# Query groups of heads two to four in alternating order, keys and values projected one head ahead

### Which function is being tuned?

```python
sx = jnp.einsum('bsh,ndh->bnsd', x, hl_w) + hl_b[None, :, None, :]
pad = sx == 0
q = jnp.einsum('bnsd,neod->bneso', sx, wq)
k = jnp.einsum('bnsd,nod->bnso', sx, wk)
v = jnp.einsum('bnsd,nod->bnso', sx, wv)
scores = jnp.einsum('bnesd,bntd->bnest', q, k) * d ** 0.5 + causal
att = jax.nn.softmax(scores, axis=-1)
qkv = jnp.einsum('bnest,bntd->bnesd', att, v)
qkv = jnp.where(pad[:, :, None], 0.0, qkv)
...
mixed = jnp.einsum('bnsed,bnse->bnsd', out.reshape(b, nh, s, ne, d), gs)
hn = layernorm(mixed + resid, ln_g, ln_b)
...
hx = jnp.where(pm, 0.0, fx @ fc1_w.T + fc1_b)
hx = jax.nn.relu(hx)
hx = jnp.where(pm, 0.0, hx @ fc2_w.T + fc2_b)
hx = layernorm(hx + fx, fnorm_g, fnorm_b)
fg = jax.nn.softmax(fout @ fgate_w.T, axis=-1)
```

### What does the change do?

In heads two to four the groups are taken in the order 8, 1, 7, 2, 6, 3, 5, 4 (7, 0, 6, 1, 5, 2, 4, 3 counted from 0); head one keeps the ascending order. Keys and values of a head are projected during the head before it (those of head one in its first three steps), queries still two steps ahead of their use. For this, the split inputs of the projections and the row copies `sx` and `kept` get 16 buffers in place of 2 and 4; the normalised result `fx` moves into the space of `x_normed`, and the network's output gets a buffer of one group. A position in the order replaces the step number wherever a buffer or a semaphore counts in order of work. The diff is cut to its core; the replacements that are left out are of the same kind.

```diff
@@ -1470,7 +1470,7 @@
 STEPS = HEADS * G
-QBUFS, XBUFS = 3, 4
+QBUFS, XBUFS = 3, 2 * G
@@ -1499,7 +1499,7 @@
         self.rest = sb("rest", [STACK, 2, GW])
-        self.sxs = sb("sxs", [STACK, 2, GW], FP16)
+        self.sxs = sb("sxs", [STACK, XBUFS, GW], FP16)
@@ -1515,8 +1515,8 @@
         self.hn, self.scale = sb("hn", [P, GT, HD]), sb("scale", [P, GT])
-        self.fx = sb("fx", [P, T, D])
-
+        self.fx = core.xn
+        self.hx = sb("hx", [P, GT, D])
@@ -1562,7 +1562,10 @@
     def __init__(self):
-        self.units = [(n, sg, e) for n in range(HEADS) for sg in range(G) for e in range(QS)]
+        turns = [g for i in range(G // 2) for g in (G - 1 - i, i)]
+        self.order = [n * G + (turns[i] if n else i) for n in range(HEADS) for i in range(G)]
+        self.place = {st: p for p, st in enumerate(self.order)}
+        self.units = [(st // G, st % G, e) for st in self.order for e in range(QS)]
@@ -1570,8 +1573,17 @@
 
-        def projection(st):
-            return [("X", st)] + [("Q", st, e) for e in range(QS + 1)] + [("V", st)]
+        def keys(st, gap):
+            return [("X", st)] + [None] * gap + [("Q", st, QS), ("V", st)]
+
+        def queries(p):
+            return [("Q", self.order[p], e) for e in range(QS)] if p < STEPS else []
+
+        keys_in = {0: [2, 3], 1: [4, 5], 2: [6, 7]}
+        for n in range(1, HEADS):
+            for i in range(G):
+                p = 3 + i // 2 if n == 1 else (n - 1) * G + 2 + i // 4 * 2
+                keys_in.setdefault(p, []).append(n * G + i)
@@ -1583,15 +1595,21 @@
 
-        for st in range(2):
-            ev.extend(projection(st))
+        for p in range(2):
+            ev.extend(keys(p, 0) + queries(p))
...
             n, sg, e = self.units[2 * w]
-            if e == 0 and w // 2 + 2 < STEPS:
-                coming += [projection(w // 2 + 2)[0], None, None, None] + projection(w // 2 + 2)[1:]
+            if e == 0:
+                p = w // 2
+                wanted = [keys(st, 3) for st in keys_in.get(p, [])]
+                for piece in wanted[:1] if p < 2 else wanted:
+                    coming += piece
+                coming += queries(p + 2)
+                if p < 2:
+                    coming += wanted[1]
@@ -1607,7 +1625,7 @@
                         ev.append(piece)
-                        projected += piece[0] == "V"
+                        projected += piece[0] == "Q" and piece[2] == QS - 1
@@ -1628,6 +1646,9 @@
             self.rank[x] = seen[x[0]]
+
+        self.needed = [max([self.rank["Q", st, e] for e in range(QS)] +
+                           [self.rank["Q", k, QS] for k in range(st // G * G, st + 1)]) for st in self.order]
@@ -1680,7 +1701,8 @@
                 "S": s["h2_read"], "U": s["hxT_in"], "W": s["fg_read"]}
-    group = lambda g: slice(g * GT, (g + 1) * GT)
+    last_group = lambda g: sch.order[STEPS - G + g] % G
+    group = lambda g: slice(last_group(g) * GT, (last_group(g) + 1) * GT)
@@ -1713,7 +1735,7 @@
                     w = h.wqs[:, head(st), e, :, :] if e < QS else h.wks[:, head(st), :, :]
-                    nc.tensor.matmul(bank[0:STACK, :], w.rearrange("r k o -> r (k o)"), h.sxs[:, st % 2, :],
+                    nc.tensor.matmul(bank[0:STACK, :], w.rearrange("r k o -> r (k o)"), h.sxs[:, st % XBUFS, :],
@@ -1729,7 +1751,7 @@
                     if r == 0 and c == 0:
-                        pe.wait_ge(s["qk_split"], (QS + 1) * (u // QS + 1))
+                        pe.wait_ge(s["qk_split"], sch.needed[u // QS])
@@ -1768,7 +1790,7 @@
                     if j == 0:
-                        pe.wait_ge(s["v_in"], w // 2 + 1)
+                        pe.wait_ge(s["v_in"], sch.order[w // 2] + 1)
@@ -1807,7 +1829,7 @@
                     for r in range(GT):
-                        last = nc.tensor.transpose(bank[:, r * P:(r + 1) * P], h.fx[:, g * GT + r, :], core.ident[:, :])
+                        last = nc.tensor.transpose(bank[:, r * P:(r + 1) * P], h.fx[:, last_group(g) * GT + r, :], core.ident[:, :])
@@ -1926,14 +1948,14 @@
                     st = x[1]
-                    low = h.sxs[2 * HD:STACK, st % 2, :]
+                    low = h.sxs[2 * HD:STACK, st % XBUFS, :]
...
                     lo = 2 * HD if e < QS else HD
-                    dst = h.qT[lo:lo + HD, st % QBUFS, e, :] if e < QS else h.kT[lo:lo + HD, head(st) % 2, cols(st)]
+                    dst = h.qT[lo:lo + HD, sch.place[st] % QBUFS, e, :] if e < QS else h.kT[lo:lo + HD, head(st) % 2, cols(st)]
@@ -1971,7 +1994,7 @@
                         pool.drain()
-                        nc.gpsimd.tensor_tensor(hn, hn, h.sx[:, st % XBUFS, :, :], ALU.add)
+                        nc.gpsimd.tensor_tensor(hn, hn, sx, ALU.add)
@@ -1994,7 +2017,7 @@
                         pool.drain()
-                        nc.gpsimd.tensor_tensor(h.fx[:, tiles(st), head(st) * HD:(head(st) + 1) * HD], hn,
+                        nc.gpsimd.tensor_tensor(h.fx[:, tiles(sch.order[st]), head(st) * HD:(head(st) + 1) * HD], hn,
@@ -2007,7 +2030,7 @@
                     _, g, piece = x
-                    hx, ysum, scale = by_head(core.xn[:, group(g), :]), h.ysum[:, :, :], h.yscale[:, :]
+                    hx, ysum, scale = by_head(h.hx[:, :, :]), h.ysum[:, :, :], h.yscale[:, :]
@@ -2061,7 +2084,7 @@
                     if st >= XBUFS:
-                        dve.wait_ge(s["z_done"], st - XBUFS + 1)
+                        dve.wait_ge(s["z_done"], (head(st) - 1) * G)
@@ -2080,7 +2103,7 @@
                     w = x[1]
-                    st, e = w // 2, w % 2 * 2
+                    st, e, kept = w // 2, w % 2 * 2, h.kept[:, sch.order[w // 2] % XBUFS, :, :]
```

More of the change, by code:

```diff
@@ L1830, in _ @@
                     for r in range(GT):
-                        last = nc.tensor.transpose(bank[:, r * P:(r + 1) * P], core.xn[:, g * GT + r, :],
+                        last = nc.tensor.transpose(bank[:, r * P:(r + 1) * P], h.hx[:, r, :],
                                                    core.ident[:, :])
@@ L1850, in _ @@
                     nc.scalar.activation(h.sx32[:, st % 2, :], ring_bank(x)[0:STACK, :], ACT.Identity, bias=bias)
-                    nc.scalar.activation(h.sxs[:, st % 2, :], ring_bank(x)[0:STACK, :], ACT.Identity,
+                    nc.scalar.activation(h.sxs[:, st % XBUFS, :], ring_bank(x)[0:STACK, :], ACT.Identity,
                                          bias=bias).then_inc(s["sx_high"], 1)
@@ L1855, in _ @@
                     lo = 2 * HD if e < QS else HD
-                    dst = h.qT[0:STACK, st % QBUFS, e, :] if e < QS else h.kT[0:STACK, head(st) % 2, cols(st)]
+                    dst = h.qT[0:STACK, sch.place[st] % QBUFS, e, :] if e < QS else h.kT[0:STACK, head(st) % 2, cols(st)]
                     act.wait_ge(s["qk_sums"], sch.rank[x])
@@ L1953, in _ @@
                     _, st, piece = x
+                    sx = h.sx[:, sch.order[st] % XBUFS, :, :]
                     g, mixed, sums, hn = h.gs[:, st % 2, :, :], h.mixed[:, :, :, :], h.sums[:, :, :], h.hn[:, :, :]
@@ L2093, in _ @@
                     dve.drain()
-                    nc.vector.tensor_tensor(a, a, h.kept[:, st % XBUFS, :, :].unsqueeze(2).broadcast_to([P, GT, 2, HD]),
+                    nc.vector.tensor_tensor(a, a, kept.unsqueeze(2).broadcast_to([P, GT, 2, HD]),
                                             ALU.mult)
@@ L2124, in _ @@
                     dve.drain()
-                    nc.vector.tensor_tensor(hn, hn, h.sx[:, st % XBUFS, :, :], ALU.add)
+                    nc.vector.tensor_tensor(hn, hn, h.sx[:, sch.order[st] % XBUFS, :, :], ALU.add)
                     dve.drain()
@@ L2142, in _ @@
                     dve.drain()
-                    nc.vector.tensor_tensor(h.fx[:, tiles(st), head(st) * HD:(head(st) + 1) * HD], hn,
+                    nc.vector.tensor_tensor(h.fx[:, tiles(sch.order[st]), head(st) * HD:(head(st) + 1) * HD], hn,
                                             rows(h.lnb[:, :], GT), ALU.add).then_inc(s["z_done"], 1)
@@ L2174, in _ @@
                     g = x[1]
-                    bank, hx, fx = ring_bank(x), core.xn[:, group(g), :], h.fx[:, group(g), :]
+                    bank, hx, fx = ring_bank(x), h.hx[:, :, :], h.fx[:, group(g), :]
                     dve.wait_ge(s["h2_sums"], g + 1)
@@ L2194, in _ @@
                     g = x[1]
-                    hx = core.xn[:, group(g), :]
+                    hx = h.hx[:, :, :]
                     dve.wait_ge(s["fg_exp"], g + 1)
```

### What does the profiler show before the change?

The page is one execution under the profiler, slowest core; times in us unless marked ns, Lnnn a source line. Parts: engine busy times, 40 slices in busy tenths (PEclk is TensorE's granted clock), DMA queues, the critical chain, the costliest instruction groups (busy, mean ns, idle before and its releaser), DMA issues. The chain is left out here.

```text
span 5221.4 us, 81951 instructions
## 1 busy us (share of the span) xinstructions
PE 4516.9 (87%) x29008; PEld 2592.7 (50%) x29008; DVE 3402.7 (65%) x5380; ACT 2908.5 (56%) x4561; POOL 1138.0 (22%) x1938
## 2 busy tenths in 40 slices
PE   7778879958999989999899998999949887785998
PEld 3666668843333333333333333333338884574665
DVE  8875579946666456664566635566459986887554
ACT  6644467735555646556465664555536654564555
POOL 6100000023221233112331123443100000002555
PEclk9988999978999979999799997999969998897999
DMA  2750134400000000000000000000024420392000
GB/s 89 259 211 0 65 113 161 168 12 1 1 1 1 1 1 1 1 1 1 1 1 1 1 1 1 1 1 1 1 97 161 162 95 13 132 335 81 0 0 16
DMA packets 33685, 285.75 MB, mean 55 GB/s; under 512 B 5989, under 2 KB 14069, under 8 KB 16810
## 3 DMA queue, kind: packets, MB, share of 16 engines
q1 hardware_dynamic: 33450, 282.82, 14.8%
HBM read 280.71 MB, written 2.10 MB: 54 GB/s over the span
## 5 line engine op out<-in xcount | busy, mean ns | idle before, releaser
L2075 DVE TENSOR_REDUCE l1f_pm<-banks 128x1 f32<-128x512 f32 (+3 forms) x2304 | 1366.1, 641 | 708.1 <-PE banks L1734 423.7
L1876 ACT ACTIVATE l1f_PT<-banks 128x512 f32<-128x512 f32 (+3 forms) x2304 | 1134.4, 563 | 883.8 <-PE banks L1760 676.5
L1776 PE MATMUL banks<-l1f_PT,l1f_V 128*64 128x512 f32 (+3 forms) x4608 | 1067.2, 585 | 0.0
L1734 PE MATMUL banks<-l1f_kT,l1f_qT 96*128 96x512 f16 (+3 forms) x2304 | 808.4, 387 | 32.7 <-DVE l1f_pm L2075 31.0
L1760 PE MATMUL banks<-l1f_qT,l1f_kT 99*128 99x512 f16 (+3 forms) x2304 | 697.5, 369 | 22.9 <-ACT l1f_PT L1876 19.8
L1776 PEld LDWEIGHTS banks<-l1f_PT,l1f_V 128*64 128x64 f32 x4608 | 287.0, 139 | 504.4 <-issue 255.2
L1734 PEld LDWEIGHTS banks<-l1f_kT,l1f_qT 96*128 96x128 f16 x2304 | 228.3, 101 | 510.3 <-DVE l1f_pm L2075 297.8
L1760 PEld LDWEIGHTS banks<-l1f_qT,l1f_kT 99*128 99x128 f16 x2304 | 216.5, 99 | 309.3 <-ACT l1f_PT L1876 180.6
L1342 PE MATMUL banks<-l2g_R,l2a_PT 128*128 128x129 f32 x2048 | 258.0, 279 | 31.8 <-ACT l2a_PT L1273 27.9
L1342 PEld LDWEIGHTS banks<-l2g_R,l2a_PT 128*128 128x128 f32 x2048 | 241.2, 193 | 45.2 <-ACT l2a_PT L1273 38.8
L1342 PE MATMUL banks<-l1g_R,l1a_PT 128*128 128x129 f32 x2048 | 252.4, 276 | 11.2 <-PE banks L1327 9.0
(11 more groups left out here) (449 smaller groups left out, 7944.6 us busy)
## 6 DMA issues: line engine op xcount, KB each, us to landing
l0a_tiles<-adjT_dram SPq DMA_DIRECT2D x32, 2048.0 KB, 8.1
l1a_tiles<-adj_dram SPq DMA_DIRECT2D x32, 2048.0 KB, 8.1
l2a_tiles<-adj_dram SPq DMA_DIRECT2D x32, 2048.0 KB, 8.0
l3a_tiles<-adjT_dram SPq DMA_DIRECT2D x32, 2048.0 KB, 8.8
l3f_w<-L_ffn_w_dram SPq DMA_DIRECT2D x2, 1364.0 KB
out_dram<-x_nat SPq DMA_DIRECT2D x1, 2048.0 KB, 8.7
l2f_w<-L_ffn_expert_w_dram SPq DMA_DIRECT2D x3, 384.0 KB, 5.1
l0f_w<-L_ffn_W_dram SPq DMA_DIRECT2D x1, 1024.0 KB, 5.6
```

Source lines behind the costliest of these rows:

```text
L1734: last = nc.tensor.matmul(bank[:, 0:width], h.qT[0:STACK, u // QS % QBUFS, e, r * P:(r + 1) * P], h.kT[0:STACK, n % 2, c * GW:c * GW + wid ...
L1776: last = nc.tensor.matmul(core.psum[OUT][ee * VW:(ee + 1) * VW, lo:GW], h.V[:, n % 2, j, :], h.PT[:, k % SLOTS, ee, lo:GW], start=(j == 0) ...
L1876: nc.scalar.activation(h.PT[:, k % SLOTS, ee, lo:GW], core.psum[b % SCORE_BANKS][:, lo:GW], ACT.Exp, scale=ROOT).then_inc(s["exped"], 1)
L2075: nc.vector.tensor_reduce(h.pm[:, r, c:c + 1], ring_bank(x)[:, 0:width], AX.X, ALU.max).then_inc(s["m_read"], 1)
```

### How fast was the old version?

| What | before |
|---|---|
| time, median of 3 runs | 5221.52 us (5220.62 to 5223.0) |
| profiled execution | 5223.22 us, its span 5221.4 us |
| mean granted TensorE clock | 0.933 |
| TensorE busy over the span | 4516.9 us (87%) |
| VectorE busy | 3402.7 us (65%) |
| ScalarE busy | 2908.5 us (56%) |
| GpSimd busy | 1138.0 us (22%) |
| first and last score matmuls of the attention stage start at | 1168.0 and 3803.8 us |

### What did the forecast say?

TensorE was taken as the bound in the attention stage. Three head changes at 40 us each made 120 us to win, less some 25 us given back: net 95 us less, 5126 us, range 5085 to 5175 us.

### Did it help?

Change in run time: -2.4%.

The changed kernel takes 5097.49 us (median of 4 runs, 5096.5 to 5098.33) against 5221.28 us for the kernel before, measured alongside: a ratio of 0.9762, 95% interval 0.9745 to 0.9779, or 124 us less. The profiled execution of the changed kernel took 5096.5 us, its span 5094.7 us; the mean granted clock rose from 0.933 to 0.950.

A forecast was written before the change was run, and what follows sets the result against it.

The forecast's parts named there:

- at a head's end the maxima may run only two tiny steps ahead: Where a head ends, during its longest group's exponentials: VectorE has nothing left, 5.08 us busy in 50.
- The sum: Three low stretches at a head's change hold 103.8 us of full-speed work: 110 us, not 150, so 40 us each, 120 us.
- all of much the same shape: The three changes of a head were taken as alike, each costing 40 us.
- What is given back: Some 25 us lost: stalls of a few us in six short-group steps, extra projections at head one's start, the last two groups' networks.
- three short groups in a row that crowd one bank: After a head's end, serial steps share one bank: TensorE busy 42 to 44 us in 50, clock 0.91, 0.67, 0.84.
- The wait for the buffer goes too: At a head's change, VectorE's single 15.1 us wait for GpSimd to free a buffer vanishes with sixteen buffers for four.
- The rival: Nine short groups standing alone each cost 13 to 14 us, 120 us together, winning nothing: 5236 us; slower had chance 0.04.

### Why was the prediction right in direction and 29 us too cautious?

The time was forecast at 5126 us (5085 to 5175) and measured at 5097.49 us.

**The cause.** The lead is how many blocks of row maxima are issued ahead of the exponentials that need them, 84 in most of a head. The prediction said that at a head's end the maxima may run only two tiny steps ahead, that VectorE then runs dry, and that the clock falls with it. This is the main cause of the measured gain: in the kernel before the lead fell to 30 at each change of a head and had to be refilled, and in the changed kernel it stays at 84. Issuing the projections of the kernel before three steps ahead, with the order of the groups untouched, gave 85 of the 124 us (5135.74 us). Draining the lead of the changed kernel by force, with its order untouched, took 85 us away again (5182.68 us). The drain doesn't lose time at once: the last two query sets of head one, run while the lead fell in the kernel before, took 56 us there and 62 us in the changed kernel:

```profile
1771.00:1827.00 56.00, 52.89 (x261) 17.77 (x262) 13.36 (x28) 35.25 (x73) 3.80 (x13) 1.00 0.00 1
...
1776.00:1838.00 62.00, 60.41 (x289) 20.18 (x287) 40.42 (x70) 37.34 (x74) 5.24 (x11) 1.00 0.00 1
```

It is the refill that costs, some 27 us of maxima alone, paced by VectorE, with ScalarE idle, and at half clock. The half clock accompanies the refill and is not what makes it long: from 1850 to 1875 us VectorE was busy 24.2 of the 25 us, so at full clock TensorE would have waited for it. What the clock cost elsewhere in the loss wasn't measured.

**What stood to be won.** The sum took 40 us for each of three changes, 120 us. Heads two and three gained 38 and 39 us; head four gained 64 us. The step that failed is "all of much the same shape": head four was costlier, 689 us against 645 us for head two, as the small network shares its steps, and it also no longer projects keys and values, which head three now does in its place as head one does for head two. The second part is in part the mirror of what head one pays below: counted in the list of events, head four issues 24 projection pieces where it issued 42, and head one 88 where it issued 70. That it isn't all shows with every projection three steps ahead, which takes only 7 pieces out of head four: it gained 43 us there, against 26 and 27 us in heads two and three. A finer division of the 25 us wasn't measured.

**What is given back.** The prediction set 25 us: a few in each of six short steps, the start, and the end. Measured: 11 us in head one, 4 us at the end, and nothing that shows in the short steps of heads two and three; the shortest, 8 rounds of exponentials long, took 16 us with TensorE busy 15.46 us at full clock. So this term was too large by 10 us, and the gain too small by 21 us (141 for 120). Together that is 31 us by the spans, where the medians show a miss of 29 us.

**The turns themselves.** The prediction put part of the loss on three short groups in a row that crowd one bank. That reading was wrong as to the row: with ascending order, queries three steps ahead and the keys spread over the long last steps of the head before, heads two and three took 608 and 607 us, the same as with long and short in turns, and the kernel 5105.59 us. What does cost is a short step in which keys, values and queries of a later step are all projected. With every projection three steps ahead, keys included, the step of group 0 took 34 us at a clock of 0.65, and heads two and three 12 us more each. The changed kernel takes keys and values out of the short steps, and the turns keep the maxima supplied with only two steps of queries ahead. Early keys are no gain alone: as placed here, with ascending order, the kernel took 5224.09 us against 5220.53 us of the kernel before beside it, as the lead then still falls, to 42 and once more to 58. Turns alone can't be had, as group 7 comes first in them and needs the keys of all eight groups.

**The buffers.** "The wait for the buffer goes too": it goes, and is worth nothing. With eight row buffers in the kernel before, the time was 0.9991 of before (0.9981 to 1.000); the same copies then waited for TensorE.

**The other side.** The rival, a dip in clock of 13 to 14 us at each of nine lone short groups, didn't occur: the clock was 1.00 and 0.99 over heads two and three, and 0.96 over head four, where the small network runs too, against 0.93 in the kernel before.

### What carries over to other kernels?

When one engine is kept ahead of another by a queue, look at the place where the lead is capped by something else: a cap counted in steps is a poor one when steps differ eightfold in size, and should be wide enough for the smallest steps that follow. The stretch in which the lead drains looks fast; the price comes at the refill, so judge both together. Multiply busy time by the granted clock before calling a longer busy time more work. And where the clock is low, look whether another engine is busy all the time there: if it is, the clock isn't what to mend.

### What did the runs show of the hardware?

TensorE fell to its lower clock without any long wait. From 1800 to 1850 us its longest single wait in the kernel before was 1.3 us (total us, times, longest):

```profile
PE banks L1734 <- DVE l1f_pm L2075: 1.8, 2, 1.3
```

It was busy 41.89 of the 50 us, and the clock still went from 1.00 over slices of 5 us at 0.96, 0.70, 0.66 and 0.82 to 0.50 at 1850 us. It then stayed at 0.50 for 25 us while TensorE counted as busy 4.58 to 5.00 us of every 5. The Trainium skill, page "TensorE: Matmul & The Clock Gate", section "Part 1: The HAM clock gate", names 1.2 and 2.4 GHz as the two levels and says that recent activity sets them. The slices agree on the two levels (0.50 and 1.00). On activity they add that the busy time of the profile doesn't tell the level: matmuls that VectorE paces, at some 0.57 us for each maximum, counted as busy over 90% of the time at the lower clock (23.7 of 25 us).
